# A recommendation tower on one core: ids of eight small tables spread over the partitions by TensorE instead of by DMA

## What was changed

The ids of the eight picked features come in one load to 8 partitions x 512. VectorE converts them, and TensorE multiplies them with a column of an 8x8 identity, broadcast to 125 columns, which gives feature n's ids on 125 partitions in PSUM; ScalarE copies the even ones to SBUF and VectorE the odd ones. The two memsets of VectorE move behind the first table's work, and the matmuls that only keep TensorE busy go from 14 to 4 ahead of it and 5 behind it. The ids in SBUF are now f32.

```diff
-WARM = 14
+WARM = 4
+WARM_AGAIN = 5
-        pick_ids = sb("pick_ids", [KP, NP, B], I32)
+        pick_ids = sb("pick_ids", [KP, NP, B])
+        id_rows = sb("id_rows", [NP, B], I32)
+        id_rows_r = sb("id_rows_r", [NP, B], F32R)
+        which = sb("which", [NP, NP], F32R)
 # SyncE
             sp.dma_start(ids_sb[:], ids).then_inc(ids_in, 16)
+            sp.dma_start(id_rows[:], picked_ids).then_inc(id_rows_in, 16)
...
                     sp.dma_start(table[a:b, n % RAW], src[a:b]).then_inc(table_in[n % RAW], 16)
-                    sp.dma_start(pick_ids[a:b, n], bass.AP(picked_ids.tensor, n * B, [[0, b - a], [1, B]])
-                                 ).then_inc(table_in[n % RAW], 16)
 # GpSimd, ahead of the gathers
+            pool.wait_ge(ident_ready, 1)
+            pool.tensor_copy(which[:], ident[0:NP, 0:NP]).then_inc(which_ready, 1)
             pool.wait_ge(ids_in, 16)
+        def ps_ids(n):
+            bank = n % 4
+            return ps_g[0:KP, bank // 2, bank % 2]
 # VectorE
             dve.memset(ident[:], 0.0).then_inc(zeroed, 1)
-            dve.memset(xt[:].rearrange("p t s j f -> p (t s j) f")[:, :, NF:Q], 0.0)
-            dve.memset(gram[:], 1.0).then_inc(pads_ready, 1)
+            dve.wait_ge(id_rows_in, 16)
+            dve.tensor_copy(id_rows_r[:], id_rows[:]).then_inc(id_rows_ready, 1)
+            def keep_ids(n):
+                dve.wait_ge(ids_spread, n + 1)
+                dve.tensor_copy(pick_ids[:, n], ps_ids(n)).then_inc(pick_ids_dve, 1)
             dve.wait_ge(row_no_ready, 2)
+            keep_ids(1)
             for n in range(NP):
-                dve.wait_ge(table_in[n % RAW], 64 * (n // RAW + 1))
                 if n == 0:
+                    dve.wait_ge(pick_ids_act, 1)
                     one_hots(n, 0, KC // 2)
+                    keep_ids(3)
                     table_rest(n, 0, KC // 2)
                     one_hots(n, KC // 2)
                     table_rest(n, KC // 2, KC)
+                    keep_ids(5)
+                    keep_ids(7)
+                    dve.memset(xt[:].rearrange("p t s j f -> p (t s j) f")[:, :, NF:Q], 0.0)
+                    dve.memset(gram[:], 1.0).then_inc(pads_ready, 1)
...
 # ScalarE
+            def keep_ids(n):
+                act.wait_ge(ids_spread, n + 1)
+                act.copy(pick_ids[:, n], ps_ids(n)).then_inc(pick_ids_act, 1)
...
+            keep_ids(0)
+            keep_ids(2)
             hi(0)
+            keep_ids(4)
+            keep_ids(6)
 # TensorE
             for i in range(WARM):
-                pe.matmul(ps_g[:, 0, 0, 0:P], ident[:], ident[:], start=True, stop=True)
+                pe.matmul(ps_1[:, 0], ident[:], ident[:], start=True, stop=True)
+            pe.wait_ge(which_ready, 1)
+            pe.wait_ge(id_rows_ready, 1)
+            for n in range(NP):
+                if n >= 4 and n % 2 == 0:
+                    pe.wait_ge(pick_ids_act, 1 + (n - 4) // 2)
+                if n >= 4 and n % 2:
+                    pe.wait_ge(pick_ids_dve, 1 + (n - 4) // 2)
+                pe.matmul(ps_ids(n), which[:, n:n + 1].to_broadcast([NP, KP]), id_rows_r[:],
+                          start=True, stop=True).then_inc(ids_spread, 1)
+            for i in range(WARM_AGAIN):
+                pe.matmul(ps_1[:, 0], ident[:], ident[:], start=True, stop=True)
             pe.wait_ge(dense_in, 16)
```

More of the change, by code:

```diff
@@ L126, in dlrm_tower @@
         small_in = sem("small_in")
+        id_rows_in = sem("id_rows_in")
+        id_rows_ready = sem("id_rows_ready")
+        which_ready = sem("which_ready")
+        ids_spread = sem("ids_spread")
+        pick_ids_act = sem("pick_ids_act")
+        pick_ids_dve = sem("pick_ids_dve")
         gathered = [[sem(f"gathered_{t}_{g}") for g in range(NG)] for t in range(TILES)]
@@ L292, in _ @@
                     table_rest(n, KC // 2, KC)
+                    keep_ids(5)
+                    keep_ids(7)
+                    dve.memset(xt[:].rearrange("p t s j f -> p (t s j) f")[:, :, NF:Q], 0.0)
+                    dve.memset(gram[:], 1.0).then_inc(pads_ready, 1)
                 else:
                     table_rest(n)
+                    if n == 1:
+                        dve.wait_ge(pick_ids_dve, 1)
+                    if n % 2 == 0:
+                        dve.wait_ge(pick_ids_act, 1 + n // 2)
                     one_hots(n)
@@ L316, in _ @@
         def _(act):
+            def keep_ids(n):
+                act.wait_ge(ids_spread, n + 1)
+                act.copy(pick_ids[:, n], ps_ids(n)).then_inc(pick_ids_act, 1)
             def hi(n):
-                act.wait_ge(table_in[n % RAW], 64 * (n // RAW + 1))
+                act.wait_ge(table_in[n % RAW], 32 * (n // RAW + 1))
                 if n >= 2:
@@ L325, in hi @@
                     act.wait_ge(row_no_ready, 2)
+                if n % 2:
+                    act.wait_ge(pick_ids_dve, 1 + n // 2)
+                else:
+                    act.wait_ge(pick_ids_act, 1 + n // 2)
                 for c in range(KD, KC):
@@ L475, in products @@
                     pe.wait_ge(pads_ready, 1)
+                    pe.wait_ge(pick_ids_act, NP // 2)
+                    pe.wait_ge(pick_ids_dve, NP // 2)
                     pe.wait_ge(picked_ready, NP)
```

## The program it belongs to

```python
e = jnp.stack([tbl_i[ids[:, i]] for i in range(26)], axis=1)     # 512 x 26 x 128, tables of 1000 to 125000 rows
combined = jnp.concatenate([dense[:, None, :], e], axis=1)       # 512 x 27 x 128
inter = jnp.einsum('bfd,bgd->bfg', combined, combined)[:, iu0, iu1]   # 351 pairs of each example
h = jnp.concatenate([dense, inter, dense], axis=1)
h = jnp.maximum(h @ W_top1 + b_top1, 0.0)                        # 607 x 512
h = jnp.maximum(h @ W_top2 + b_top2, 0.0)                        # 512 x 256
y = h @ W_top3                                                   # 256 x 1
```

## Baseline

| | us |
|---|---|
| median of 3 runs | 128.54 |
| lowest, highest | 127.27, 130.73 |
| the profiled execution's span | 128.8 |
| PE busy | 112.0 |
| ACT busy | 80.8 |
| POOL busy | 76.5 |
| DVE busy | 67.4 |

### One profiled run, no edit

One profiled execution on the slowest core, in us unless ns is written; L12 is line 12 of the kernel. 1 busy time (PEld: TensorE's weight loads), 2 busy tenths in 40 slices (PEclk: granted clock), 3 DMA queues, 4 the chain that ended last, 5 costly groups with the idle time before them and its releaser, 6 DMA issues.

```text
span 128.8 us, 2173 instructions
## 1 busy us (share of the span) xinstructions
PE 112.0 (87%) x728; PEld 98.6 (77%) x728; DVE 67.4 (52%) x231; ACT 80.8 (63%) x234; POOL 76.5 (59%) x80
## 2 busy tenths in 40 slices
PE   5979699999999899678999785999958599988993
PEld 5967568878777689568999575999935599987891
DVE  5495999799799259900545800055560005494011
ACT  3075987998996359984566974076695405695020
POOL 3887878787888787877778787777877000001000
PEclk9999999999999999999999975799999559999999
DMA  3999999999996121212112121221212000000000
GB/s 95 258 267 256 250 255 232 244 250 250 282 354 178 43 64 46 61 46 72 53 52 62 41 71 48 60 66 43 64 41 75 22 5 0 0 0 6 15 0 1
DMA packets 7401, 13.61 MB, mean 106 GB/s; under 512 B 2285, under 2 KB 3469, under 8 KB 7390
## 3 DMA queue, kind: packets, MB, share of 16 engines
q1 hardware_dynamic: 5054, 8.75, 26.2%
q0 software_dynamic: 2336, 4.73, 13.7%
HBM read 13.26 MB, written 0.00 MB: 103 GB/s over the span
## 4 chain that ended last, share of the span: by engine, by line
PE 41%; DVE 14%; POOL 12%; ACT 10%; issue 8%; DMA 8%; SPq 4%
POOL rows L229 12%; PE ps_g L486 11%; PE ps L515 9%; PE ps L452 7%; PE ps L453 6%; DVE onehot L273 5%; DMA pick_ids<-picked_ids 5%; DVE gram L256 5%; ACT gram L256 3%; PE ps_t L465 3%; DVE table_lo L281 3%; ACT xt L350 3%; PE ps_g L515 2%; DMA rows<-tbl,ids_sb 2%; PE ps_g L532 2%
## 5 line engine op out<-in xcount | busy, mean ns | idle before, releaser
L229 POOL DMA_INDIRECT rows<-tbl,ids_sb x72 | 75.2, 1045 | 23.1 <-issue 21.0
L256 DVE COPY gram<-ps_g 26x32 f32<-26x32 f32 x128 | 23.4, 182 | 43.5 <-PE ps_g L486 41.3
L256 ACT COPY gram<-ps_g 26x32 f32<-26x32 f32 x128 | 22.8, 178 | 17.8 <-PE ps_g L486 16.0
L486 PE MATMUL ps_g<-xt 128*122 128x108 f32 x256 | 31.6, 281 | 2.0 <-DVE side L258 1.0
L486 PEld LDWEIGHTS ps_g<-xt 128*122 128x122 f32 x256 | 30.5, 198 | 2.9 <-DVE side L258 1.3
L452 PE MATMUL ps<-onehot,table_hi 125*128 125x512 f32 x64 | 25.9, 404 | 1.9 <-DVE onehot L273 1.4
L453 PE MATMUL ps<-onehot,table_lo 125*128 125x512 f32 x64 | 25.3, 395 | 0.0
L273 DVE TENSOR_SCALAR onehot<-pick_ids,row_no 125x512 fp32r<-125x512 int32 x56 | 23.0, 479 | 1.9 <-DMA pick_ids<-picked_ids 1.9
L350 ACT COPY xt<-ps_t 128x512 f32<-128x512 f32 (+1 forms) x20 | 18.8, 979 | 5.4 <-PE ps_t L465 5.3
L465 PE MATMUL ps_t<-ident,rows 128*128 128x128 f32 x72 | 12.3, 294 | 5.3 <-DMA rows<-tbl,ids_sb 3.4
L452 PEld LDWEIGHTS ps<-onehot,table_hi 125*128 125x128 f32 x64 | 12.0, 187 | 6.2 <-issue 3.6
(11 more groups left out here) (37 smaller groups left out, 74.9 us busy)
## 6 DMA issues: line engine op xcount, KB each, us to landing
table<-tbl SPq DMA_DIRECT2D x8, 448.0 KB
pick_ids<-picked_ids SPq DMA_DIRECT2D x8, 224.0 KB
rows<-tbl,ids_sb POOLq DMA_INDIRECT x72, 2.6
w_sb<-w_pairs SPq DMA_DIRECT2D x1, 1024.0 KB, 10.4
wd_parts<-w_dense SPq DMA_DIRECT2D x1, 512.0 KB, 7.4
w_sb<-w SPq DMA_DIRECT2D x1, 512.0 KB, 11.6
table<-tbl SPq DMA_DIRECT2D x8, 52.0 KB
dense_sb<-dense SPq DMA_DIRECT2D x1, 256.0 KB, 5.0
```

What stands on the lines that cost most here:

```text
L229: pool.indirect_dma_start(out=rows[:, t % 2, f, :], out_offset=None, in_=tables[f], in_offset=bass.IndirectOffsetOnAxis(ap=ids_sb[:, t, f: ...
L256: copy(gram[Q * q:Q * q + NF - 1, t % 2, :, s0:s0 + PART].rearrange("p c (k s) -> p c k s", s=GB), block_j[0:NF - 1, G0 + q::NQ])
L486: last = pe.matmul(ps_g[0:MG, part % 2, i // GB, c:c + NQ * NF], xt[:, t, s].rearrange("p j f -> p (j f)")[:, 0:MG], xt[:, t, s, :, 0:NF], ...
```

## Measured

Run time went up by 2.7%.

| | before | changed |
|---|---|---|
| median, us | 129.62 (4 runs) | 131.22 (4 runs) |
| lowest, highest | 127.27, 130.73 | 130.76, 131.87 |
| profiled execution: time, span | the page has no time, 128.8 | 130.76, 128.9 |
| PE, ACT, POOL, DVE busy | 112.0, 80.8, 76.5, 67.4 | 112.0, 82.9, 77.6, 69.9 |

The ratio of the times is 1.0268, 95% interval 1.0183 to 1.0352; the verdict by 2% is unclear, since the interval lies above 1 and spans 1.02. This ratio leaves out runs more than 1.5% above the fastest of the same kernel, so it sets all four runs of the changed kernel against only two of the kernel before (127.27 and 128.54); the medians of all four differ by 1.6 us, 1.2%.

The account below looks back on a forecast made before the run. The prediction took GpSimd's gapless gather stream, not the picks, to bound the kernel. It summed 128.5 (measured before) + 0.3 (gathers) + 0 (picks) = 128.8 us, range 126.6 to 131.2.

Parts of the forecast that it names:

- no change being the likeliest: Whole kernel: within 2% of the time before had chance 0.69, faster by over 2% 0.13, slower by over 2% 0.18.
- The end hangs on GpSimd's gathers, not on the picks: GpSimd's 72 gathers run without a gap beyond 0.30 us; the last starts at 98.81 us, and a 29.05 us tail follows.
- Less DMA traffic does not speed the gathers: Gather stream: about 2 MB less DMA traffic does not help; VectorE's work lengthens gathers and gains four copies, 0 to +0.5 us.
- The prediction's example: Gathers compared: 0.96 us at 4.34 under full traffic, VectorE nearly idle; 1.39 us at 42.14, traffic almost gone, beside VectorE work.
- The picks start 1.3 us sooner: Picks: one-hots start about 1.3 us sooner, second table 3.5 us later or about 2; TensorE's later waits absorb it, 0 us.
- The base of 128.5 us: Starting time of the sum: the kernel before, measured at 128.5 us; its three times spread over 127.27 to 130.73.
- The rival named for it in the prediction: TensorE: shorter warm-up leaves a lower clock, or the picks' 3.5 us delay reaches the end; 132 us, slower by over 2% 0.18.
- +0.3 us for the gathers: GpSimd's gather stream: four more VectorE copies lengthen it, expected 0 to +0.5 us, entered in the sum as 0.3.

## Afterwards

### Why the prediction was wrong in its range and right in its path

The prediction was 128.8 us, range 126.6 to 131.2, no change being the likeliest. The measured median was 131.22 us: outside the range by 0.02 us, and above the kernel before.

- **The end hangs on GpSimd's gathers, not on the picks.** Right for the two kernels as they are. In seven traces without idle matmuls, of both kernels and of variants of them, the last gather started at 98.81 to 100.99 us, the transposes of its rows 2.45 to 2.66 us later, and TensorE had waited 1.24 to 1.81 us for rows just before these. The small copy that the change adds on GpSimd did fit into its wait for the ids: the first gather started at 2.96 us instead of 2.90.
- **Less DMA traffic does not speed the gathers; VectorE's work is what lengthens them.** The first half is right. The changed kernel reads 2.03 MB less (11.23 against 13.26 MB), and its gathers were busy 76.1 us against 75.2. With the traffic gone nothing was won on the path that sets the end, and this is why the change did not pay. The second half is what the traces say, though no run took VectorE's work away: a gather that begins with or just behind a subtraction of VectorE ends 0.90 or 0.91 us after the subtraction; with the subtraction cut in four one gather took 3.81 us, with the memsets alone moved in the kernel before one took 4.00 us. The prediction's example was misread in one point: beside the gather of 0.96 us at 4.34 us VectorE was not nearly idle, it ran a memset from 3.85 to 4.76 us. The next gather is the clean one, with VectorE idle and the DMA engines full:

```profile
5.60 0.94 POOL L229 DMA_INDIRECT rows<-tbl,ids_sb  x1 [0.30 <-issue]
```

- **The picks start 1.3 us sooner but the second table is 2 to 3.5 us later, and this is taken up.** Right for these traces: one-hots began at 5.45 us instead of 6.66, the second subtraction at 14.97 instead of 12.26, 2.71 us later, and the picks' last matmul ended at 46.1 us instead of 43.8 (from its row, start 45.70 and length 0.39; before, 43.44 and 0.39). TensorE still waited 5.7 us for gathered rows afterwards. VectorE's copies of ids took 0.64 to 0.69 us each (estimated 0.55). It is taken up only as long as the gathers are late enough. With twelve idle matmuls in TensorE's waits for the last rows one execution of the changed kernel had its last gather at 98.81 us, and no matmul waited for a gathered row at any time after the picks. Less the 2.68 us of those matmuls, it would have been ready for the last rows at about 99 us, 2.3 us before they landed (an estimate from that trace).
- **The base of 128.5 us is the term that was mis-sized most.** It was the median of three runs, taken as a level; the four runs of the same kernel in the comparison of the two kernels have 129.62 us, 1.1 us more, and on three later occasions its medians were 130.40, 131.58 and 130.31 us. The kernel spreads over 126.0 to 133.8 us in 67 runs on four occasions. A part of that spread is TensorE's clock, which the sum left out: it falls to 1.2 GHz around TensorE's waits for the last rows, and the tail from the last gather's start was then 29.1 to 30.0 us instead of 27.7 to 27.8 with the clock up. The Trainium skill says in "TensorE: Matmul & The Clock Gate", section "Part 1: The HAM clock gate", that an idle TensorE falls to that level; the traces agree (0.50 in the windows around 102 us). The rival named for it in the prediction, that the shorter warm-up leaves a low clock, did not occur as put: the first picks were slow (0.78 to 0.49 us instead of 0.40), which delayed them without effect on the end, and the fall at the end is there in both kernels.
- **The term "+0.3 us for the gathers" was too small for the pair of traces.** There it was +0.96 us: last gather at 99.77 us instead of 98.81. It was not seen that this term is a draw: nothing in the program ties GpSimd's gathers to VectorE's loop over the picks, and where a gather meets the subtraction sets how long it takes. The last gather of the kernel before started at 98.81, 98.86, 99.16 and 100.11 us in four executions that are the same up to there, that of the changed kernel at 98.81, 99.77, 99.77 and 99.97. The means of the four differ by 0.3 us, as forecast, but from values that scatter over 1.3 us that is no confirmation.

The main cause of the measured outcome: on the path that sets the end, the change removes nothing. The gathers are as long with 2.03 MB less traffic, and TensorE waits for the last of them with the picks long done. The time came out above the range because the sum started 1.1 us too low, and because the changed kernel was 1.6 us above the kernel before by medians of four runs, where 0.3 us was forecast. Repeated side by side the difference was 0.56 us by the medians and 1.0 us by the means (132.14 and 132.10 of 6 runs against 131.58 and 131.08 of 11). So a part of the 1.6 us is the spread of both kernels, from when the gathers slip past VectorE and from the clock behind the last one.

What stays open is a loss of some 1 us that is likely real. All ten runs of the changed kernel lie at 130.75 us or above, while eight of the fifteen of the kernel before on the same two occasions lie below that. Two causes are possible, and neither is shown. One is the moved memsets: moving them alone in the kernel before gave 1.06 us more, putting them first again in the changed one left 0.16 us over the kernel before, but both differences are within the spread of six to twelve runs, and the two ran on different chips. The other is the picks. In the kernel before the lowest runs had spans of 124.2 to 125.7 us; less the tails of 27.7 to 30.0 us of the traces, their last gather started at 94.2 to 98.0 us (an estimate), and the changed kernel could not follow the earliest of these, since its TensorE is ready for the last rows only at about 99 us, and rows land about 2.5 us after the start of their gather. The comparison with twelve idle matmuls in both kernels, 129.43 against 129.36 us by medians of 12 runs (0.37 us by the means), does not settle it, since there the idle matmuls themselves lay on the path that ended last. The gathers without VectorE beside them, and the copies of ids moved off VectorE, were not tried.

### What to carry to other kernels

Ask of a saved transfer whether any row on the path that sets the end was longer because of it: a gather of 0.94 us under full DMA traffic and one of 1.39 us with traffic almost gone had answered that before the change was made. Where a GpSimd stream without gaps sets the end, look at what VectorE runs beside it, and don't count on shorter VectorE operations to let it in: here one cut in four did not. When a wait is filled with idle work, look whether the wait is still there; if it is gone, the idle work is on the path and two kernels compared so are compared in something else. And before two kernels are compared at 1%, run the old one against itself: here six and seventeen runs of the same code had medians 0.87 us apart.

### What the runs showed of the hardware

- A gather on GpSimd that meets back-to-back work of VectorE can be held for long: 3.81 us through the rest of a divided subtraction and seven one-hots, 4.00 us through one subtraction and seven one-hots, against 0.94 us alone. VectorE's memset of 2.19 us beside the gathers at 12.48 and 13.73 us of the changed kernel did nothing to them (0.94 us each). With the subtraction in four the last gather started at 100.99 us, in one trace, where four traces of the changed kernel have 98.81 to 99.97.
- The clock row shows 1.00 from the start, and yet the first picks of the changed kernel, with 9 instead of 14 warm-up matmuls and with pauses among them, are slow. A clock below what that row shows would explain it; no run shows it directly.

```profile
11.49 0.78 PE L487 MATMUL ps<-onehot,table_hi 125*128 125x512 f32 x1
12.06 0.63 PE L488 MATMUL ps<-onehot,table_lo 125*128 125x512 f32 x1
12.49 0.63 PE L487 MATMUL ps<-onehot,table_hi 125*128 125x512 f32 x1
12.91 0.49 PE L488 MATMUL ps<-onehot,table_lo 125*128 125x512 f32 x1
13.24 0.40 PE L487 MATMUL ps<-onehot,table_hi 125*128 125x512 f32 x1
```

  In the kernel before they had 0.47 us for the first one, at 9.04 us, and 0.39 to 0.40 us from the second on.
- Twelve matmuls that compute nothing, put where TensorE waits anyway, shortened the tail by 1.3 to 2.2 us; the kernel before as a whole gained 0.95 us by the medians of 12 and 29 runs (129.36 against 130.31), with an interval of the ratio that just includes no gain. They cost a little too: in all four traces with them the last transposes come directly behind the last eight, 2.57 to 3.00 us after the start of the last gather, where it is 2.45 to 2.66 without them.
